# All engine queues of a Mamba and linear-attention kernel put in a new order, with split loads, late z projections, batch-major k and separate banks per half

### What is the reference?

```python
# L0: x (32, 32, 128), DI = 256, N = 16, four-tap causal convolution
ada = silu(c) @ ada_w.T + ada_b; shift, scale, gate = split(ada, 3)
xn = layernorm(x) * (1 + scale) + shift
x_in, z = split(xn @ in_proj_w.T, 2)
u = silu(causal_conv(x_in) + conv_b)
dt_r, Bm, C = split(u @ x_proj_w.T, [64, 80])
dt = softplus(dt_r @ dt_proj_w.T + dt_proj_b)
for t in range(32):                                   # the scan
    h = h * exp(dt[t] * A) + (dt[t] * u[t]) * Bm[t]
    y[t] = sum_n h * C[t]
x = x + gate * (((y + u * D_param) * silu(z)) @ out_proj_w.T)
# L1: linear attention, 16 heads of 8
xn = layernorm(x); q, k, v = xn @ Wq + bq, xn @ Wk + bk, xn @ Wv + bv
k = where(mask, -inf, k); v = where(mask, 0, v)
y = softmax(q, per head) @ (softmax(k, over time).T @ v)
h = layernorm(y) * (1 + scale2) + shift2              # scale2, shift2 from silu(emb)
out = x + silu(h) @ film_out_W + film_out_b
```

### What was edited?

The instructions of every engine stand in another order. Arithmetic of the scan and of the projections is the same. `step` becomes `multiply` and `accumulate`, and the softplus of a chunk stands between the two. Queries and keys are done by chunks of eight steps, four times, rather than by five units. The identity is a load of its own, and the large attention weights are issued later. `k_sb` is laid out by batch, the last two units' `x1n` go also straight into `x1n_bt` on ScalarE, the second half of key-value products has the three `w` banks and `y_ps`, and the last normalisation is on ScalarE.

```diff
 
 W_ORDER = [
     ("hatT", 0), ("inx", 0), ("hatT", 1), ("dt", 0), ("bc", 0), ("hatT", 2), ("rep", 0), ("rep", 1), ("inx", 2),
-    ("hatT", 3),
-    ("dt", 1), ("bc", 1), ("rep", 2), ("rep", 3), ("dtuT", 1), ("dt", 2), ("film", 0), ("bc", 2), ("dtuT", 2), ("inx", 3),
-    ("z", 0), ("z", 1), ("z", 2), ("z", 3), ("bc", 3), ("gT", 0), ("out", 0), ("dt", 3), ("dtuT", 3), ("x1T", 0),
-    ("k", 0), ("q", 0), ("gT", 1), ("qT", 0), ("out", 1), ("x1T", 1), ("k", 1), ("q", 1),
-    ("gT", 2), ("qT", 1), ("out", 2), ("x1T", 2), ("gT", 3), ("k", 2), ("q", 2), ("out", 3),
-    ("qT", 2), ("x1T", 3), ("gT", 4), ("k", 3), ("q", 3), ("out", 4), ("qT", 3), ("x1T", 4), ("k", 4), ("q", 4),
-    ("qT", 4),
+    ("hatT", 3), ("rep", 2), ("rep", 3), ("dt", 1), ("bc", 1), ("film", 0), ("dtuT", 1), ("dt", 2), ("bc", 2), ("inx", 3),
+    ("z", 0), ("z", 1), ("dtuT", 2), ("dt", 3), ("gT", 0), ("out", 0), ("bc", 3), ("dtuT", 3), ("x1T", 0), ("k", 0), ("q", 0),
+    ("gT", 1), ("out", 1), ("z", 2), ("qT", 0), ("z", 3), ("x1T", 1), ("k", 1), ("q", 1),
+    ("gT", 2), ("out", 2), ("qT", 1), ("gT", 3), ("x1T", 2), ("out", 3), ("k", 2), ("q", 2),
+    ("x1T", 3), ("gT", 4), ("out", 4), ("x1T", 4), ("qT", 2), ("k", 3), ("q", 3), ("qT", 3),
 ]
 W_READS = {"inx": 2, "dt": 2, "q": 2}
-
-
-def mamba_attention_kernel(nc, x, pack_ada, pack_in, pack_ssm, pack_att, rows, key_rows, mask_row, mask_tok, turned, dtu_by_step, bc_by_step, out):
+W_READS_AT = {("x1T", 3): 2, ("x1T", 4): 2}
+
+
...
-        kv_banks = [[dk[0][:, 0:512], dk[0][:, 512:1024], dk[1][:, 0:512], dk[1][:, 512:1024]],
-                    [dk[0][:, 0:512], dk[0][:, 512:1024], dk[1][:, 0:512], dk[1][:, 512:1024]]]
-        v_banks = [dk[0][:, 0:512], dk[0][:, 512:1024]]
-        kT_banks = [dk[1][:, 0:512], dk[1][:, 512:1024]]
-        y1_banks = [w[0], w[1]]
-        yT_banks = [w[2], y_ps]
-        fo_banks = [dk[0][:, 0:512], dk[0][:, 512:1024]]
+        dk_banks = [dk[0][:, 0:512], dk[0][:, 512:1024], dk[1][:, 0:512], dk[1][:, 512:1024]]
+        v_banks = [dk_banks[0], dk_banks[1]]
+        kT_banks = [dk_banks[2], y_ps[:, :]]
+        kv_banks = [dk_banks, [w[0][:, :], w[1][:, :], w[2][:, :], y_ps[:, :]]]
+        kv_banks = [dk_banks, [w[0][:, :], w[1][:, :], w[2][:, :], y_ps[:, :]]]
+        y1_banks = [dk_banks[0], dk_banks[1]]
+        yT_banks = [dk_banks[2], dk_banks[3]]
+        fo_banks = [w[0][:, :], w[1][:, :]]
 
         block = ctx.enter_context(nc.Block())
 
         @block.sync
         def _(sync):
             sync.dma_start(x_sb[:, 0:2, :], x[:, 0:2, :]).then_inc(x_in[0], 16)
+            sync.dma_start(ident, eye).then_inc(eye_in, 16)
             sync.dma_start(rows_sb[:, :], rows).then_inc(row_in, 16)
             sync.dma_start(in_sb[:, :], pack_in).then_inc(in_in, 16)
             sync.dma_start(x_sb[:, 2:TILES, :], x[:, 2:TILES, :]).then_inc(x_in[1], 16)
...
                     spread_c(0)
                 if t == 4:
-                    times_u(2)
-                    shift_xn(3)
-                if t == 5:
+                    times_u(1)
+                if t == 6:
                     spread_c(1)
-                if t == 12:
-                    times_u(3)
+                if t == 14:
+                    spread_c(2)
                     add_x(0)
-                if t == 13:
+                if t == 15:
                     second_rstd(0)
-                    spread_c(2)
-                if t == 17:
+                if t == 20:
                     soft_queries(0)
...
+            def affine_by_batch(unit):
+                tl = UNITS[unit][0]
+                act.wait_ge(s["dk_ready"], S - 1)
+                A(x1n_bt[:, :, tl * TT:(tl + 1) * TT].rearrange("p b t -> p t b"), by_batch(bank("x1T", unit)[:, 0:P]),
+                  ACT.Identity, bias=att("norm_b"), scale=att("norm_s")).then_inc(read_done("x1T", unit), 1)
+
+            def copy_k(c):
+                act.wait_ge(*filled("k", c))
+                if c == 0:
+                    act.wait_ge(dtu_out, 16 * (CH - 1))
+                A(k_sb[:, :, c * CT_STEPS:(c + 1) * CT_STEPS].rearrange("p b t -> p t b"), by_batch(bank("k", c)[:, 0:CT]),
+                  ACT.Copy).then_inc(read_done("k", c), 1)
...
@@ -561,62 +570,64 @@
             softplus(0)
             copy_rep(0)
             first_decays(1)
+            first_decays(2)
             copy_rep(1)
-            first_decays(2)
             first_decays(3)
             silu_u(1)
             silu_u(2)
             nc.scalar.preload_act_table_set("natural_log_exp_and_others")
-            softplus(1)
             copy_rep(2)
             first_decays(4)
             copy_rep(3)
             first_decays(5)
-            decays(1, range(0, 4))
+            softplus(1)
+            first_decays(6)
+            first_decays(7)
+            decays(1, range(0, 8))
             copy_dtu(1)
-            first_decays(6)
+            decays(1, range(8, 32))
             softplus(2)
-            decays(1, range(4, 8))
-            first_decays(7)
-            decays(1, range(8, 20))
+            silu_u(3)
+            silu_z(0)
+            silu_z(1)
+            nc.scalar.preload_act_table_set("natural_log_exp_and_others")
+            decays(2, range(0, 4))
             copy_dtu(2)
-            decays(1, range(20, 32))
-            silu_u(3)
-            for c in range(CH):
-                silu_z(c)
+            decays(2, range(4, 12))
+            copy_g(0)
+            decays(2, range(12, 20))
+            softplus(3)
+            decays(2, range(20, 32))
+            copy_dtu(3)
+            decays(3, range(0, 2))
+            affine(0)
+            decays(3, range(2, 8))
+            copy_k(0)
+            decays(3, range(8, 16))
+            copy_g(1)
+            query_exp(0)
+            decays(3, range(16, 32))
+            silu_z(2)
+            silu_z(3)
             nc.scalar.preload_act_table_set("natural_log_exp_and_others")
-            decays(2, range(0, 8))
-            copy_g(0)
-            decays(2, range(8, 10))
-            softplus(3)
-            decays(2, range(10, 18))
-            copy_dtu(3)
-            decays(2, range(18, 32))
-            affine(0)
-            copy_k(0)
-            query_exp(0)
-            decays(3, range(0, 10))
-            copy_g(1)
             copy_q(0)
-            decays(3, range(10, 32))
             affine(1)
             copy_k(1)
+            copy_g(2)
             query_exp(1)
-            copy_g(2)
             copy_q(1)
+            copy_g(3)
             affine(2)
-            copy_g(3)
             copy_k(2)
+            affine(3)
+            affine_by_batch(3)
+            copy_g(4)
             query_exp(2)
+            affine(4)
+            affine_by_batch(4)
             copy_q(2)
-            affine(3)
-            copy_g(4)
             copy_k(3)
             query_exp(3)
-            copy_q(3)
-            affine(4)
-            copy_k(4)
-            query_exp(4)
             for p in range(2):
                 act.wait_ge(s["k_sub_ready"], p + 1)
                 A(k_exp[:, half(p), :].rearrange("p b t -> p (b t)"), k_exp[:, half(p), :].rearrange("p b t -> p (b t)"),
...
                                 .broadcast_to([P, HALVES, N, B]), ALU.mult).then_inc(s["prod0"], 1)
 
-            def step(t):
-                h, before = hs[:, t % RH, :], hs[:, (t - 1) % RH, :]
+            def multiply(t):
+                before = hs[:, (t - 1) % RH, :]
                 dve.wait_ge(s["dk_ready"], t)
                 if t == 1:
                     dve.wait_ge(s["drive_ready"], 1)
                 else:
                     dve.wait_ge(s["h_ready"], t - 1)
                 V.tensor_tensor(dk[t % 2][:, :], dk[t % 2][:, :], before, ALU.mult).then_inc(s["mul_done"], 1)
+
+            def accumulate(t):
+                h = hs[:, t % RH, :]
                 dve.wait_ge(s["drive_ready"], t + 1)
                 if t >= RH:
                     dve.wait_ge(s["y_mm"], (t - RH) // TT + 1)
...
             dve.wait_ge(s["a_exp_ready"], 1)
             V.tensor_scalar(a_neg[:, :], a_exp[:, :], -1.0, None, ALU.mult).then_inc(s["a_ready"], 1)
             softplus(0)
             dve.wait_ge(*emptied("dt", 0))
-            dve.wait_ge(s["a_ready"], 1)
-            first_products(1)
             dve.wait_ge(*emptied("inx", 0))
             first_dtu(0)
             first_dtu(1)
+            dve.wait_ge(s["a_ready"], 1)
+            first_products(1)
             copy_bc(0)
             first_products(2)
-            scale_xn(2)
-            first_dtu(2)
-            first_dtu(3)
             first_products(3)
-            first_stats(3)
-            first_hat(3)
             for t in range(1, S):
-                step(t)
+                multiply(t)
+                if t == 1:
+                    first_dtu(2)
+                    first_dtu(3)
+                if t == 2:
+                    first_dtu(6)
+                    first_dtu(7)
+                if t == 4:
+                    softplus(1)
```

(204 more changed lines are left out.)

215 lines of the change are left out of this document (100 added, 115 removed).

### Where does the old version spend its time?

How to read it: one execution, slowest core, us unless ns; L and a number is a source line. 1 busy time by engine, 2 the same in 40 slices (tenths; PEclk the granted TensorE clock), 3 DMA queues, 4 the chain that set the end, 5 groups by cost and what they waited for, 6 DMA issues and landing times.

```text
span 240.3 us, 3300 instructions
## 1 busy us (share of the span) xinstructions
PE 176.1 (73%) x1196; PEld 130.4 (54%) x1196; DVE 140.8 (59%) x242; ACT 88.1 (37%) x184; POOL 94.0 (39%) x172
## 2 busy tenths in 40 slices
PE   6699958618960998695097765895857968957693
PEld 5478847516750977563084744564633634655442
DVE  1062496598194618238749689558496435846851
ACT  3002547515799117627917293100102021360020
POOL 1202219509959633307941877606410221000300
PEclk9999999956995699769679797569795595575555
DMA  6400000001274600000450000000000003000002
GB/s 221 172 0 0 3 3 0 1 0 12 91 137 111 113 3 5 5 3 13 134 93 0 0 24 2 0 3 0 0 22 0 14 3 96 1 0 3 3 0 89
DMA packets 12849, 8.28 MB, mean 34 GB/s; under 512 B 5136, under 2 KB 12187, under 8 KB 12832
## 3 DMA queue, kind: packets, MB, share of 16 engines
q1 hardware_dynamic: 12400, 6.58, 11.6%
q10 hardware_dynamic: 432, 1.48, 1.9%
HBM read 6.13 MB, written 1.93 MB: 34 GB/s over the span
## 4 chain that ended last, share of the span: by engine, by line
PE 57%; DVE 17%; ACT 16%; issue 4%; DMA 3%; POOL 0%; SPq 0%; DVEq 0%; ACTq 0%
PE dk L1090 11%; ACT a L518 8%; DVE dk L709 6%; PE w L1015 5%; DVE hs L714 5%; PE y_ps L1112 4%; PE w L1041 4%; DMA in_sb<-in_pack_in_dram 3%; PE w L1037 2%; PE w L1134 2%; DVE a L928 2%; ACT a L504 2%; PE w L1154 2%; PE w L1166 2%; PE w L1156 2%
## 5 line engine op out<-in xcount | busy, mean ns | idle before, releaser
L372 POOL TENSOR_SCALAR drive<-rep,b_col 128x256 f32<-128x256 f32 x124 | 60.6, 508 | 29.2 <-DVE hs L714 18.1
L1090 PE MATMUL dk<-in_sb,a 128*128 128x128 f32 x248 | 41.4, 322 | 36.3 <-DVE hs L714 17.0
L1090 PEld LDWEIGHTS dk<-in_sb,a 128*128 128x128 f32 x248 | 34.1, 167 | 45.5 <-DVE hs L714 19.0
L709 DVE TENSOR_TENSOR dk<-dk,hs 128x1024 f32<-128x1024 f32 x31 | 38.0, 1225 | 10.4 <-PE dk L1090 8.8
L714 DVE TENSOR_TENSOR hs<-dk,drive 128x1024 f32<-128x1024 f32 x31 | 38.0, 1225 | 4.4 <-POOL drive L372 0.5
L518 ACT ACTIVATE a<-dt,a_neg 128x256 f32<-128x256 f32 x96 | 39.3, 501 | 0.0
L1112 PE MATMUL y_ps<-hs,c_diag 128*32 128x256 f32 x256 | 19.8, 417 | 0.0
L1015 PE MATMUL w<-xn,w_taps 128*128 128x256 f32 x48 | 12.9, 430 | 0.0
L390 POOL TENSOR_TENSOR q_exp<-q_exp,q_inv 128x256 f32<-128x256 f32 (+1 forms) x5 | 2.8, 558 | 24.3 <-DVE q_inv L774 24.3
L1015 PEld LDWEIGHTS w<-xn,w_taps 128*128 128x128 f32 x48 | 10.4, 224 | 2.3 <-issue 0.7
L731 DVE TENSOR_TENSOR cond_rep<-w,gate_tok 128x256 f32<-128x256 f32 (+1 forms) x5 | 1.9, 372 | 16.5 <-PE w L1134 16.5
(11 more groups left out here) (156 smaller groups left out, 299.8 us busy)
## 6 DMA issues: line engine op xcount, KB each, us to landing
rep<-dtu_by_step SPq DMA_DIRECT2D x12, 256.0 KB, 4.5
dtu_by_step<-dtu_tok SPq DMA_DIRECT2D x3, 256.0 KB, 2.2
att_sb<-in_pack_att_dram ACTq DMA_DIRECT2D x1, 707.0 KB, 7.4
turned<-x_sb SPq DMA_DIRECT2D x32, 16.0 KB, 1.5
a<-turned SPq DMA_DIRECT2D x1, 512.0 KB, 4.0
out_dram<-a SPq DMA_DIRECT2D x2, 256.0 KB, 2.4
ada_sb<-in_pack_ada_dram ACTq DMA_DIRECT2D x1, 418.0 KB, 4.3
x_sb<-in_x_dram SPq DMA_DIRECT2D x1, 384.0 KB, 7.4
```

The source lines that it names most:

```text
L372: last = ts(into, rep[:, c % 2, j, :], b_col[:, c % 2, j, n:n + 1], 0.0, ALU.mult, ALU.add)
L709: V.tensor_tensor(dk[t % 2][:, :], dk[t % 2][:, :], before, ALU.mult).then_inc(s["mul_done"], 1)
L1090: last = turn(dk[t % 2][:, n * DI + h * P:n * DI + (h + 1) * P], a[:, c % 2, h, j, n * QN:(n + 1) * QN, :].rearrange("p n b -> p (n b)"), ...
```

### How fast was the old version?

| quantity | value |
|---|---|
| median of 3 runs | 239.64 us (239.61 to 245.13) |
| the profiled execution | 242.05 us, span 240.3 us |
| PE busy | 176.1 us (73%) |
| PE weight load busy | 130.4 us (54%) |
| VectorE busy | 140.8 us (59%) |
| ScalarE busy | 88.1 us (37%) |
| GpSimd busy | 94.0 us (39%) |
| mean granted PE clock | 0.785 |
| first scan multiply starts | 38.47 us |

### Did it help?

The edit saved 10.7% of the run time.

The changed kernel takes 214.74 us (median of 4 runs, 213.5 to 215.87) against 240.85 us before (median of 4 runs, 239.61 to 245.13); the ratio is 0.893 with a 95% interval of 0.882 to 0.904. Its profiled execution took 215.87 us, with a span of 214.0 us.

What follows compares the result with a forecast made beforehand. The prediction took the scan to set the pace, with VectorE waiting 51.6 of 144 us. Its sum was 240 - 25 (scan) - 5 (tail) - 1 (start) = 209 us, range 196 to 225.

Steps and rivals of the forecast that it cites:

- waits went and work stayed: Scan on VectorE: no scan arithmetic removed; 25 of the 51.6 us idle between 48 and 192 us go.
- 25 us for the scan: Scan: 30 us gained by spacing consumers behind producers, less 5 for holes that move elsewhere.
- The start gains 1 to 2 us: Ahead of the scan: the separate identity load gains 1 to 2 us, entered in the sum as 1.
- step 8 starts 12 us sooner: Scan, up to step 8: a count of the queues put its start about 12 us sooner.
- step 16 starts 25 us sooner: Scan, up to step 16: start about 25 us sooner, since a chunk's 32 decays run without holes.
- Only 5 us for the scan after step 16: Scan after step 16: only 5 us more, as VectorE (36.26 of 52 us) and PE (38.16) are close to full.
- The tail gains about 5: Kernel's end: about 5 us from output bias matmuls in idle time, separate key-value banks and last normalisation on ScalarE.
- The way to the other side: Three rotating banks: PE waits 4.5 us seven or eight times, 34 us back, ending at 243; no separate chance given.

### Why was the prediction right in sum, and where its terms failed?

The prediction was 209 us with 196 to 225 as range; measured were 214.74. **The main cause is the one forecast: waits went and work stayed.** VectorE's busy time fell by 4.1 us, the span by 26.3. The largest single part is VectorE's waiting for PE in steps 24 to 31: its idle time there fell from 9.9 to 1.2 us, and with VectorE's consumers moved back close behind PE 8.1 us of the scan's gain were lost again (2.5 in steps 8 to 16, 1.2 in steps 16 to 24, 4.4 in steps 24 to 31).

How the 26.3 are made up was forecast badly. The sum had 25 us for the scan, 5 for the tail and 1 for the start; the profiles show 13.5, 5.2 and 8.0, less 0.4 between scan and tail. The scan fell short by 11.5 us and the start gave 7.0 too much, so that the sum came out within 6 us of the measured time is in part luck.

- **"The start gains 1 to 2 us" was too low by a factor of 4 or more. It gained 8.0.** The first scan multiply starts at 30.48 us instead of 38.47. With the new loads and PE's new first queue alone, in the old kernel, it starts at 32.97 us, all six later stretches keep their lengths to within 0.3 us, and the time falls from 240.86 to 236.53. PE used to wait until 8.1 us for a pack that held the identity and the input weights, and did the matmuls of `ada` after that; in the new order `ada` runs at 5.5 us and the convolution's taps at 6.3. The other 2.5 us go with GpSimd's queue, by the traces alone: with the new start alone, its last reciprocal root ahead of the first drive ran at 30.3 us after a wait of 2.38 us, and the first state and drive followed it; after the whole change it is done at 20.9. The step that failed was to cost the load and not the queue behind it.
- **The count that step 8 starts 12 us sooner was wrong: 6.8, all from the start.** Steps 1 to 8 took 41.19 us before and 42.34 after. The first softplus wait moved from step 1 to step 4 and grew from 2.58 to 6.69 us: by the traces, the copies for the drive now stand ahead of the softplus on PE and ScalarE, so it was made later, 21 us after step 1 instead of 8. A consumer that is put back three steps gains nothing when its producer is put back as far. Step 8 needs all 32 decays of its chunk, and they still end late, at 70.8 us.
- **The count that step 16 starts 25 us sooner, since the decays run without holes, was half right: 12.0 us.** The decays do not run without holes. ScalarE's timeline in the kernel after (brackets give the idle time before an instruction and who ended it):

```profile
72.58 1.28 ACT L481 ACT_TABLE_LOAD   x1
79.25 0.84 ACT L481 ACTIVATE u<-w,ssm_sb 128x256 f32<-128x256 f32 x2 [5.38 <-PE w L1033]
84.65 0.60 ACT L486 ACTIVATE z_s<-w 128x512 f32<-128x512 f32 x1 [4.57 <-PE w L1048]
86.39 0.60 ACT L486 ACTIVATE z_s<-w 128x512 f32<-128x512 f32 x1 [1.14 <-PE w L1048]
...
97.17 0.60 ACT L528 ACTIVATE hat<-w 128x512 f32<-128x512 f32 x1 [3.48 <-PE w L1141]
...
102.65 4.88 ACT L521 ACTIVATE a<-dt,a_neg 128x256 f32<-128x256 f32 x12
```

  ScalarE stands idle for 5.38 + 4.57 + 1.14 + 3.48 = 14.6 us in front of activations of PE results. The softplus of the next chunk is through VectorE at 81.9 us only, so in this order decays could fill 7.3 us of it. They end at 107.5 us, and PE waits 8.55 us for them at that moment. When PE's convolution was put behind the transposes of step 9, VectorE's wait there fell from 4.08 to 0.71 us, one of 3.62 us came up at step 10, and steps 8 to 16 took 36.68 us instead of 36.77: the wait was moved and not removed. With VectorE's softplus a step sooner and twelve decays ahead of those waits the stretch took 33.4 us; its value for the whole time was not measured cleanly. Of the 5.2 us that the stretch did gain, 2.5 were lost when VectorE's consumers were moved back close behind PE; the cause of the rest is open.
- **Only 5 us for the scan after step 16, since VectorE and PE are close to full there, was too low: 9.5 us, 9.0 of them in steps 24 to 31.** VectorE was idle for 9.9 of 30.92 us there and is idle for 1.2 of 21.89 now. With VectorE's readers of z gate, projection and queries moved back to their old distance behind PE, these steps took 26.25 us, and the kernel 222.68 instead of 214.74. So the distance is shown to be worth 4.4 us of the 9.0 in this stretch and 7 to 8 us in the whole kernel. The other 4.7 us of the stretch were not separated. VectorE's waits tell where they went: at the same distance they were 3.96, 1.61 and 2.93 us in the kernel before and 0.53, 1.97 and 1.37 in this run. Larger query and key groups are not the cause here, since both stretches have the same key and query matmuls; PE's own order and its clock remain. The prediction's fault was to take PE's busy time after step 16 (38.16 of 52 us) as fixed. In steps 24 to 31 PE did nearly the same matmuls in 15.90 us instead of 22.34, as its granted clock went from 0.78 to 0.96.
- **"The tail gains about 5" held: 5.2.** From the first key-value product to the end it took 21.70 us instead of 26.93. With banks, bias and normalisation as before that stretch took 27.79 us. The new tail took 22.61 us even in a profile where PE's clock was 0.63 there, so the clock is the smaller part. With the bias alone back in front of the projections the stretch took 24.27 us, 2.6 more, and the kernel 218.91: most of one of the two pairs, at 2.00 us each, is hidden behind ScalarE's last activation. The two value bias pairs, which the change also puts apart, stay on the chain at 2.00 us each, and the stretch from step 31 to the products kept its length (31.46 and 31.87 us). The kernel before had both output bias pairs on the chain, 4.0 us, where the prediction read one.
- **The way to the other side, three rotating banks that make PE wait on a late reader, did not show.** It needed seven or eight waits of 4.5 us. The trace after shows PE waiting 0.27 us at one such place, the bias matmuls ahead of the first softplus, for VectorE's scaling of the normalised x (L683), which reads the bank that they fill.

### What carries over to other kernels?

Cut both traces at the same events of the loop and subtract stretch by stretch. The totals here hid that steps 1 to 8, which the change rearranged most, lost 1.1 us, and that the start, which it seemed to touch least, gave 8.0. A consumer is far enough behind only if its producer keeps its place. In a queue that runs in order, look for work that is ready and stands behind work that is not; what that was worth here was not measured cleanly.

### What did the runs show of the hardware that was not expected?

- PE's clock rose as the waits went. In steps 24 to 31 the clock was 0.78 in the kernel before, 0.87 with the consumers moved back close behind PE and 0.96 in the kernel after, as VectorE's idle time fell from 9.9 to 5.2 to 1.2 us. How much of the time saved is cause of the higher clock and how much is its effect was not separated. The two levels show in single groups: the same bias and projection matmuls of one chunk (L1055 and L1059) took 2.07 + 3.78 us in the kernel after and 1.13 + 1.99 in the run with PE's convolution put behind the transposes of step 9. These are the levels of 1.2 and 2.4 GHz. The Trainium skill, TensorE: Matmul & The Clock Gate, Part 1: The HAM clock gate, says that the default is the throttled state and that activity releases it. The three windows agree in direction only: PE was busy for 72 to 73% of each.
- The clock also moves a whole run. The timelines of these two kernels show PE idle for 2.26 us before the same transposes, at 41.79 us in the kernel after and at 42.42 in the other, and from there the kernel after went on at half clock (first line) and the other did not (second line):

```profile
45.95 3.78 PE L1059 MATMUL w<-u,w_dt 128*128 128x256 f32 x8
```

```profile
45.82 1.99 PE L1059 MATMUL w<-u,w_dt 128*128 128x256 f32 x8
```

  Steps 1 to 8 then took 42.34 us in the kernel after and 38.85 in the other, though they have the same instructions in the same order up to there. That is more than some edits are worth; a stretch that an edit touches is a better witness than the end time. What decides which level is granted was not found.
- A table load on ScalarE costs 1.28 us at this place and no more: 87.01 to 88.29 us, with the next decay at 88.30. The Trainium skill, ScalarE: Activation LUTs, What ACT_TABLE_LOAD costs, adds a drain of about 1.38 us to each switch. No such gap stands around this load: the activation ahead of it ended at 86.99 us. The measurement decides.
